# A Mamba and mixture-of-experts layer: some scan inputs made by ScalarE and TensorE, and the gate of the output moved from GpSimd to VectorE

## The chip, the core and the metric

The kernel runs on one core of a Trainium2 chip. The core has five engines, each with an instruction queue of its own that it works through in order: TensorE (PE, matrix products and transposes, which write PSUM), VectorE (DVE), ScalarE (ACT), GpSimd (POOL) and SyncE (SP, which here only issues DMAs). Engines meet at semaphores. The metric is the device time of one execution in microseconds; the time stated for a kernel is the median of several runs.

## The reference

Input x is 4 sequences of 2048 rows of 256. The layer is LayerNorm(x + Mamba(x)), then LayerNorm(x1 + MoE(x1)). The Mamba part runs forwards and backwards over each sequence, with 512 channels and 16 states each:

```python
xn = x * lax.rsqrt(jnp.mean(x * x, axis=-1, keepdims=True) + EPS) * norm_w
xi, z = split(jnp.einsum('bld,ed->ble', xn, in_proj_w))
# for each direction:
xc = silu(causal_dwconv(xi));  dt, Bm, Cm = split(xc @ xproj_w.T)
delta = softplus(dt @ dtproj_w.T + dtproj_b);  A = -exp(A_log)
h = exp(dlt[:, :, None] * A) * h + (dlt * xt)[:, :, None] * bt[:, None, :]
y = einsum('bdn,bn->bd', h, ct) + Dp * xc;  y = y * silu(z)
y = 0.5 * y_f + 0.5 * y_b[:, ::-1]
out = jnp.einsum('bld,ed->ble', y, out_proj_w) + residual
```

The MoE part has 8 true and 2 null experts, softmax routing with the two best of ten, and a 256x256 matrix with a bias for each true expert.

## The kernel before

**Phase one** makes y of both directions. A unit is 1024 positions of one sequence in one direction; there are 16 units, forward and backward mixed. A unit has 64 steps: 4 groups of 128 channels by 16 states n. In step s the recurrence over 1024 positions is one scan instruction on VectorE (`scan`, L876 to L896), state = decay * state + drive, where decay = exp(delta * A) and drive = (delta * xc) * B = dx * B. Around it, for each step:

- *drive*. In 13 of 16 steps PE spreads the row B_n over 128 partitions into the PSUM bank u_ps (`spread`, L470) and VectorE multiplies it by dx in place (L874). In 3 of 16 steps (`POOL_DRIVES`) a DMA brings the row and GpSimd multiplies (L970), and ACT then writes the decay into u_ps (L727).
- *decay*, an exponential of 128x1024 on ACT, made three steps ahead (L706).
- *weigh*, state times the row C_n, on GpSimd (L979), then *reduce*, eight transposes on PE that add up y in PSUM (L488), three steps behind the scan.

Between the steps each engine does the front of later units, at step numbers written in tables (`CONV_AT`, `XI_AT`, `Z_AT` and so on): projection of x to xi and z, convolution (three taps on PE, the fourth on VectorE, L858), the products for B, C and delta, softplus (ACT, GpSimd and the minimum of L865 on VectorE), dx (GpSimd, L962). z goes through one buffer `sz`, gets its SiLU on ACT and is stored. Each group's y goes to memory, in one array for each direction. Two PSUM banks (`work`) serve the front in an order listed beforehand (`bank_order`); PE may not claim a bank until its reader has freed it.

The order is written out by hand: at step s each engine's `unit` function issues its pieces in a fixed order, and an engine that waits holds back all behind it in its queue.

**Phase two** (`experts`) goes through 16 chunks of 512 rows. GpSimd adds both directions' y and multiplies by SiLU(z) (`gate`, L1172 and L1174, a chunk ahead); PE turns the product (L1211), ACT copies it out of PSUM (L1313), PE projects it (L1220); VectorE adds the residual (L1345) and normalizes (L1352 to L1365, the first norm into `v`, the second into `result`). Then come the router, 18 items of expert products on PE through three PSUM banks (L1255 and L1266), and VectorE's weighted adds (L1440, L1448), which free the banks.

## Time and profile before

| what | value |
|---|---|
| median of 3 runs | 4582.76 us (4581.48 to 4583.07) |
| profiled execution: time, span | 4584.0 us, 4581.5 us |
| VectorE busy | 4036.7 us, 88% |
| GpSimd busy | 3522.3 us, 77% |
| TensorE busy, mean granted clock | 3418.9 us, 75%, 0.873 |
| ScalarE busy | 2181.2 us, 48% |

Busy times are sums over the span. Phase one fills some four fifths of it and phase two the rest, and they have different limits, so the views of stretches say more than these shares. A granted clock of 1 is TensorE's upper level of 2.4 GHz; half of it is the lower level, 1.2 GHz, and a number between is the mean over a stretch that saw both.

### The profile page before, as it was taken

What the parts mean: (1) busy time and instruction counts of PE and PEld (TensorE: products, weight loads), DVE (VectorE), ACT (ScalarE), POOL (GpSimd) and SP (SyncE); (2) the same over time, 40 slices, a digit from 0 to 9 for tenths busy, and PEclk for the clock granted to TensorE, in tenths of its full rate; (3) what the DMA queues carried; (4) which work ended last, traced back from release to release, by engine and by line L of the source; (5) the groups of instructions that cost most, each with busy time, mean ns of one, the idle gap of its engine ahead of it and who ended that gap; (6) DMA issues with size and microseconds to landing.
All of it is one profiled execution on the core that took longest, in us unless ns stands there. A gap on an engine that the chain in (4) does not pass through costs nothing. (4 is left out here: it accounts for less than half of the span.)

```text
span 4581.5 us, 44886 instructions
## 1 busy us (share of the span) xinstructions
PE 3418.9 (75%) x14720; PEld 2043.9 (45%) x14720; DVE 4036.7 (88%) x3419; ACT 2181.2 (48%) x2924; POOL 3522.3 (77%) x1573
## 2 busy tenths in 40 slices
PE   7777777777777776777677767767676638888988
PEld 3444444444444444544444444444444435444544
DVE  0899999999999999999999999999999956666666
ACT  4555656555656665665556555555555410000000
POOL 0889998999899989999998999899989952222220
PEclk9888888889888989888898889888887769999999
DMA  4556565656566666666666666565655551221210
GB/s 132 187 186 228 199 221 189 221 197 228 187 226 203 217 201 211 218 208 208 211 211 206 213 204 205 201 204 193 207 183 189 196 203 69 97 87 73 78 73 14
DMA packets 312827, 822.88 MB, mean 180 GB/s; under 512 B 30728, under 2 KB 123408, under 8 KB 304432
## 3 DMA queue, kind: packets, MB, share of 16 engines
q1 hardware_dynamic: 312624, 820.35, 53.2%
q8 instruction: 105, 1.72, 0.2%
q14 instruction: 98, 0.80, 0.1%
HBM read 742.66 MB, written 77.59 MB: 179 GB/s over the span
## 5 line engine op out<-in xcount | busy, mean ns | idle before, releaser
L979 POOL TENSOR_TENSOR state<-state,c_sb 128x1024 f32<-128x1024 f32 x1024 | 2440.9, 2402 | 267.1 <-ACT carry L720 160.9
L488 PEld LDWEIGHTS y_ps<-ident,state 128*128 128x128 f32 x8192 | 1083.6, 157 | 716.1 <-issue 373.4
L488 PE MATMUL y_ps<-ident,state 128*128 128x128 f32 x8192 | 1225.3, 301 | 147.4 <-POOL state L979 100.9
L706 ACT ACTIVATE decay<-delta,neg_a 128x1024 f32<-128x1024 f32 x832 | 946.2, 1139 | 608.7 <-DVE state L895 543.6
L477 PE MATMUL u_ps<-parts,row_sel 128*128 128x512 bf16 x1664 | 580.5, 435 | 805.3 <-DVE state L895 783.4
L874 DVE TENSOR_TENSOR u_ps<-dx,u_ps 128x1024 f32<-128x1024 f32 x832 | 1006.5, 1210 | 20.8 <-PE u_ps L477 20.8
L895 DVE TENSOR_TENSOR_SCAN state<-decay,carry,u_ps 128x1024 f32<-128x1024 f32 x416 | 976.3, 2347 | 14.8
L895 DVE TENSOR_TENSOR_SCAN state<-decay,u_ps 128x1024 f32<-128x1024 f32 x416 | 951.3, 2287 | 14.4
L477 PEld LDWEIGHTS u_ps<-parts,row_sel 128*128 128x128 bf16 x1664 | 116.8, 102 | 1039.6 <-DVE state L895 914.1
L1255 PE MATMUL pE<-w_exp,x1T 128*128 128x512 f32 x1024 | 498.4, 633 | 85.5 <-DVE v L1440 85.5
L1179 POOL TENSOR_SCALAR rs<-mv 128x4 f32<-128x4 f32 x32 | 7.3, 228 | 652.4 <-DVE mv L1356 652.4
L970 POOL TENSOR_TENSOR decay<-decay,dx 128x1024 f32<-128x1024 f32 x192 | 454.3, 2366 | 0.6 <-DMA decay<-bc_rows 0.4
L720 ACT ACTIVATE carry<-state 128x1 f32<-128x1 f32 x512 | 102.1, 199 | 736.5 <-DVE state L895 701.7
L432 PE MATMUL work<-win,tap_diag 128*128 128x512 f32 x768 | 428.9, 647 | 0.0
L1440 DVE SCALAR_TENSOR_TENSOR v<-pE,cw,v 128x256 f32<-128x256 f32 x512 | 247.0, 482 | 125.2 <-PE pE L1255 105.1
L1255 PEld LDWEIGHTS pE<-w_exp,x1T 128*128 128x128 f32 x1024 | 194.9, 201 | 307.3 <-issue 181.3
L727 ACT ACTIVATE u_ps<-delta,neg_a 128x1024 f32<-128x1024 f32 x192 | 213.0, 1110 | 155.6 <-DVE state L895 154.4
L887 DVE TENSOR_TENSOR_SCAN state<-u_ps,decay 128x1024 f32<-128x1024 f32 x96 | 218.0, 2270 | 28.2 <-ACT u_ps L727 28.2
L887 DVE TENSOR_TENSOR_SCAN state<-u_ps,carry,decay 128x1024 f32<-128x1024 f32 x96 | 223.6, 2329 | 20.4 <-ACT u_ps L727 20.4
L466 PE MATMUL work<-rows,w_dt 16*128 16x512 f32 x256 | 214.8, 932 | 0.2 <-ACT parts L660 0.2
L432 PEld LDWEIGHTS work<-win,tap_diag 128*128 128x128 f32 x768 | 153.4, 206 | 64.6 <-issue 23.5
L444 PE MATMUL work<-xc,w_x 128*128 128x512 f32 x256 | 153.4, 711 | 38.5 <-ACT xnT L610 33.6
(116 smaller groups left out, 3411.6 us busy)
## 6 DMA issues: line engine op xcount, KB each, us to landing
c_sb<-bc_rows SPq DMA_DIRECT2D x1024, 512.0 KB, 6.0
decay<-bc_rows SPq DMA_DIRECT2D x192, 512.0 KB, 3.8
y_dir<-ys SPq DMA_DIRECT2D x128, 256.0 KB, 5.8
...
```

The lines of the kernel that those rows point to most:

```text
L432: last = nc.tensor.matmul(bank(key)[:, :], tap_diag[:, d, m, k, :], win[:, h, m, at:at + T], start=(k == 0), stop=(k == PE_TAPS - 1))
L466: nc.tensor.matmul(bank(key)[:, :], w_dt[:, d, m * P:(m + 1) * P], rows[0:RANK, half(h)], start=True, stop=True).then_inc(bank_full[PLACE[ ...
L477: last = nc.tensor.matmul(u_ps[s % 2][:, half(h)], row_sel[:, n:n + 1].to_broadcast([P, P]), parts[:, u % 2, half(h)], start=True, stop=True)
L488: last = nc.tensor.matmul(y_ps[:, k * P:(k + 1) * P], state[:, r % RING, k * P:(k + 1) * P], ident[:, :], is_transpose=True, start=(n == 0 ...
L706: nc.scalar.activation(decay[:, s % DECAYS, :], delta[:, g % 2, :], ACT.Exp, scale=neg_a[:, unit_of(u)[2], m, n:n + 1]).then_inc(decay_rea ...
L874: nc.vector.tensor_tensor(out=u_ps[s % 2][:, :], in0=dx[:, g % 2, :], in1=u_ps[s % 2][:, :], op=ALU.mult).then_inc(drive_done, 1)
L887: nc.vector.tensor_tensor_scan(state[:, s % RING, way], u_ps[s % 2][:, way], decay[:, s % DECAYS, way], first, ALU.mult, ALU.add).then_inc ...
L895: nc.vector.tensor_tensor_scan(state[:, s % RING, way], decay[:, s % DECAYS, way], u_ps[s % 2][:, way], first, ALU.mult, ALU.add).then_inc ...
L970: nc.gpsimd.tensor_tensor(out=decay[:, s % DECAYS, :], in0=decay[:, s % DECAYS, :], in1=dx[:, g % 2, :], op=ALU.mult).then_inc(pool_drive_ ...
L979: nc.gpsimd.tensor_tensor(out=state[:, s % RING, :], in0=state[:, s % RING, :], in1=c_sb[:, s % CRING, :], op=ALU.mult).then_inc(hc_ready, 1)
L1255: last = nc.tensor.matmul(pE[m % BANKS][:, :], x1T[:, slot, k, t * P:(t + 1) * P], w_exp[:, k, e * 2 * DM:(e + 1) * 2 * DM], start=(k == 0 ...
L1440: nc.vector.scalar_tensor_tensor(out=v[:, slot, t, :], in0=pE[m % BANKS][:, (e % 2) * DM:(e % 2 + 1) * DM], scalar=cw[:, slot, t, e:e + 1] ...
```

## The change

Of the 64 steps of a unit, GpSimd now makes the drives of 8 (`POOL_STEPS`, 12 before) and ACT with PE those of 14 (`ACT_STEPS`); VectorE makes the other 42 (52 before). For ACT's, PE transposes dx of a group once (`turn_dx`, ACT copies it to `dxT`) and the rows of B once for each unit (`turn_b`), so that positions lie on partitions and B_n is one number for each partition; ACT scales dx by it in eight pieces (`scale_dx`), and PE turns the pieces back into u_ps (`turn_drive`).

The forward y is stored, and in the backward unit of the same positions loaded and added in PSUM by PE (`add_fwd`), so that one array of y is left. z is stored without its SiLU, in quarters, by way of the xi buffer; it is computed with channels on partitions. x of the first four chunks is loaded at the start.

In phase two GpSimd's gate goes. PE turns y (a chunk ahead), ACT makes SiLU(z), VectorE multiplies the two (`gate`) from PSUM, and PE projects the product without a copy by ACT between. The expert weights have a semaphore of their own.

```diff
-POOL_DRIVES = (2, 5, 13)
+POOL_STEPS = (2, 4, 18, 20, 34, 40, 50, 52)
+ACT_STEPS = (9, 11, 13, 15, 25, 27, 29, 31, 42, 44, 46, 59, 60, 62)
...
+START = (1, 1, 1, 2)
...
+            dxT = sb("dxT", [P, TC])
+            dxs = sb("dxs", [P, 2, TC])
+            bT = sb("bT", [P, 2, TC // P, NS])
...
+            def z_at(q, m):
+
+                if q >= 4:
+                    return io[:, m, :]
+                return (dxs if q % 2 else c_sb)[:, m // 2, half(m % 2)]
...
+                def store_z(q, m):
+
+                    freed(sp, ("z", q, m))
+                    sp.dma_start(z_dram[q, :, m * T:(m + 1) * T], z_at(q, m)).then_inc(z_stored[m], 16)
...
-                def store_z(q):
-
-                    sp.wait_ge(sz_done, q + 1)
-                    sp.dma_start(z_dram[q, :, :], sz[:, :, :].rearrange("p t n -> p (t n)")).then_inc(sz_stored, 16)
...
+                def load_fwd(u, m):
+
+                    b, c, d = unit_of(u)
+                    sp.wait_ge(y_stored, 32 * (CT * forward_unit(u) + m + 1))
+                    k = CT * (u // 4 * 2 + u % 2) + m
+                    wait(sp, fwd_added, 2 * k)
+                    for h in (0, 1):
+                        sp.dma_start(y_fwd[:, half(h)].rearrange("p (t e) -> p t e", e=P),
+                                     y_half[2 * c + h].rearrange("p (t e) -> p t e", e=DI)[:, :, tile(m)]).then_inc(fwd_loaded, 16)
...
+                def turn_dx(g, h):
+
+                    key = ("turn_dx", g, h)
+                    claim(key)
+                    pe.wait_ge(dx_ready, g + 1)
+                    for k in range(TT):
+                        last = nc.tensor.transpose(bank(key)[:, tile(k)], dx[:, g % 2, tile(TT * h + k)], ident[:, :])
+                    last.then_inc(bank_full[PLACE[key] % 2], 1)
+
+                def turn_drive(s):
+
+                    k = act_until(s)
+                    wait(pe, scan_done, s - 1)
+                    pe.wait_ge(scaled, k + 1)
+                    for t in range(TC // P):
+                        last = nc.tensor.transpose(u_ps[s % 2][:, tile(t)], dxs[:, k % 2, tile(t)], ident[:, :])
+                    last.then_inc(act_drive_done, 1)
+
...
+                def add_fwd(u, m, h):
+
+                    k = CT * (u // 4 * 2 + u % 2) + m
+                    pe.wait_ge(fwd_loaded, 32 * (k + 1))
+                    nc.tensor.matmul(y_ps[:, half(h)], ident[:, :], y_fwd[:, half(h)], start=False, stop=False,
+                                     skip_group_check=True).then_inc(fwd_added, 1)
...
-                    if not pool_driven(s):
+                    if act_driven(s):
+                        turn_drive(s)
+                    elif not pool_driven(s):
                         spread(u, j, s)
...
-                def silu_z(q):
-
-                    freed(act, ("z", q, 2))
-                    freed(act, ("z", q, 3))
-                    nc.scalar.activation(sz[:, :, :], sz[:, :, :], ACT.Silu).then_inc(sz_done, 1)
...
+                def dx_taken(g, h):
+
+                    key = ("turn_dx", g, h)
+                    full(act, key)
+                    nc.scalar.activation(dxT[:, half(h)], bank(key)[:, :], ACT.Copy).then_inc(free_sem(key), 1)
+
+                def scale_dx(s):
+
+                    g, n = divmod(s, NS)
+                    u, k = s // SPU, act_until(s)
+                    freed(act, ("turn_dx", g, 0))
+                    freed(act, ("turn_dx", g, 1))
+                    if k < 2:
+                        for m in range(CT):
+                            act.wait_ge(z_stored[m], 64)
+                    freed(act, ("turn_b", u, 0))
+                    wait(act, act_drive_done, k - 1)
+                    for t in range(TC // P):
+                        last = nc.scalar.activation(dxs[:, k % 2, tile(t)], dxT[:, tile(t)], ACT.Copy, scale=bT[:, u % 2, t, n:n + 1])
+                    last.then_inc(scaled, 1)
...
+                    if s + 2 < STEPS and act_driven(s + 2):
+                        scale_dx(s + 2)
...
-                        dve.wait_ge(drive_done, s + 1 - drives_until(s + 1))
-                        dve.wait_ge(decay_ready, s + 1 - drives_until(s + 1))
+                        if act_driven(s):
+                            dve.wait_ge(act_drive_done, act_until(s + 1))
+                        else:
+                            dve.wait_ge(drive_done, s + 1 - pool_until(s + 1) - act_until(s + 1))
+                        dve.wait_ge(decay_ready, s + 1 - pool_until(s + 1))
...
-                    if not pool_driven(s):
+                    if not pool_driven(s) and not act_driven(s):
                         drive(u, j, s)
+                    if s == 2:
...
-                sp.dma_start(w_exp[:, :, e * DM:(e + 1) * DM], expert_w[e].rearrange("(k p) e -> p k e", p=P)).then_inc(w_loaded, 16)
+                sp.dma_start(w_exp[:, :, e * DM:(e + 1) * DM], expert_w[e].rearrange("(k p) e -> p k e", p=P)).then_inc(e_loaded, 16)
...
-            def gate(c, slot):
-
-                pool.wait_ge(in_loaded[slot], loads_of(c, slot))
-                nc.gpsimd.tensor_tensor(out=yf[:, slot, :, :], in0=yf[:, slot, :, :], in1=yb[:, slot, :, :], op=ALU.add).then_inc(summed, 1)
-                pool.wait_ge(summed, c + 1)
-                nc.gpsimd.tensor_tensor(out=yf[:, slot, :, :], in0=yf[:, slot, :, :], in1=sz[:, slot, :, :], op=ALU.mult).then_inc(gated, 1)
-
...
-            def turn(c, slot, t):
-
-                if t == 0:
-                    pe.wait_ge(gated, c + 1)
-                if t > 1:
-                    pe.wait_ge(yT_taken, TT * c + t - 1)
+            def turn(c, slot):
+
+                pe.wait_ge(in_loaded[slot], loads_of(c, slot))
+                wait(pe, x1T_taken, 2 * c)
+                wait(pe, v_ready, 2 * c)
                 for k in range(CT):
-                    last = nc.tensor.transpose(pT[t % 2][:, k * P:(k + 1) * P], yf[:, slot, t, k * P:(k + 1) * P], ident[:, :])
-                last.then_inc(turned, 1)
-
-            def project(c, slot, t):
-
-                if t == 0:
-                    wait(pe, v_ready, 2 * c)
-                pe.wait_ge(yT_taken, TT * c + t + 1)
-                for k in range(CT):
-                    last = nc.tensor.matmul(pO[t // 2][:, (t % 2) * DM:(t % 2 + 1) * DM], yT[:, t, k, :], w_out[:, k, :],
-                                            start=(k == 0), stop=(k == CT - 1))
-                if t % 2:
-                    last.then_inc(proj_ready, 1)
+                    for t in range(TT):
+                        last = nc.tensor.transpose((pT + pO)[k][:, t * P:(t + 1) * P], y[:, slot, t, k * P:(k + 1) * P], ident[:, :])
+                    last.then_inc(turned, 1)
+
+            def project(c):
+
+                pe.wait_ge(gated, CT * (c + 1))
+                for t in range(TT):
+                    for k in range(CT):
+                        last = nc.tensor.matmul(pO[t // 2][:, (t % 2) * DM:(t % 2 + 1) * DM], yg[:, k, t * P:(t + 1) * P], w_out[:, k, :],
+                                                start=(k == 0), stop=(k == CT - 1))
+                    if t % 2:
+                        last.then_inc(proj_ready, 1)
 
...
-                for t in range(TT):
-                    if more:
-                        turn(c + 1, 1 - slot, t)
-                    if t < TT - 1:
-                        pairs(c, slot, 0, range(t, t + 1))
-                    if more and t > 0:
-                        project(c + 1, 1 - slot, t - 1)
                 if more:
-                    project(c + 1, 1 - slot, TT - 1)
-                pairs(c, slot, 0, range(TT - 1, TT))
+                    project(c + 1)
+                pairs(c, slot, 0)
...
+                if exists(c, 2):
+                    turn(c + 2, slot)
                 pairs(c, slot, 3)
                 biases(c, 1)
...
-            pe.wait_ge(w_loaded, 16 * (4 + NE))
             pe.wait_ge(made, 2)
-            turn(0, 0, 0)
-            for t in range(TT):
-                if t + 1 < TT:
-                    turn(0, 0, t + 1)
-                project(0, 0, t)
+            turn(0, 0)
+            pe.wait_ge(w_loaded, 16 * 4)
+            project(0)
             transpose(0, 0)
             router(0, 0)
+            turn(1, 1)
+            pe.wait_ge(e_loaded, 16 * NE)
             run(pe, body)
...
+            def silu(c, slot):
+
+                act.wait_ge(in_loaded[slot], loads_of(c, slot))
+                nc.scalar.activation(z[:, slot, :, :], z[:, slot, :, :], ACT.Silu).then_inc(z_ready, 1)
+                nc.scalar.preload_act_table_set(EXP_AND_LOG)
...
+            def gate(c, slot):
+
+                dve.wait_ge(z_ready, c + 1)
+                for k in range(CT):
+                    dve.wait_ge(turned, CT * c + k + 1)
+                    nc.vector.tensor_tensor(out=yg[:, k, :], in0=z[:, slot, k, :], in1=(pT + pO)[k][:, :], op=ALU.mult).then_inc(gated, 1)
...
+                        gate(c + 2, slot)
```

Line numbers below are those of each kernel's own file. On VectorE, steps 8 to 10 of the first unit (`u_ps1` is the bank of odd steps) read so before:

```order
L865 SCALAR_TENSOR_TENSOR series<-logs,series 128x1024
L874 TENSOR_TENSOR u_ps1<-dx,u_ps1 128x1024
L895 SCALAR_TENSOR_TENSOR state<-decay,u_ps1 128x1024
L858 SCALAR_TENSOR_TENSOR xc<-win,taps,work1 128x512
L874 TENSOR_TENSOR u_ps0<-dx,u_ps0 128x1024
L895 SCALAR_TENSOR_TENSOR state<-decay,u_ps0 128x1024
```

and so now, from the same softplus minimum on:

```order
L1008 SCALAR_TENSOR_TENSOR series<-logs,series 128x1024
L1041 SCALAR_TENSOR_TENSOR state<-decay,u_ps1 128x1024
L1017 TENSOR_TENSOR u_ps0<-dx,u_ps0 128x1024
L1041 SCALAR_TENSOR_TENSOR state<-decay,u_ps0 128x1024
L1001 SCALAR_TENSOR_TENSOR xc<-win,taps,work0 128x512
```

The drive of step 9 (`u_ps1<-dx,u_ps1`) is gone, and its scan follows the minimum at once; step 10 keeps its drive.

On PE, steps 9 and 10 of that unit before (`u_ps` the spread of B, `work` the convolution, `y_ps` the reduction):

```order
L477 MATMUL u_ps1<-parts,row_sel 128x512 x2
L432 MATMUL work1<-win,tap_diag 128x512
L488 MATMUL y_ps<-ident,state 128x128 x8
L477 MATMUL u_ps0<-parts,row_sel 128x512 x2
L432 MATMUL work0<-win,tap_diag 128x512
```

and steps 10 and 11 now, where `u_ps1<-ident,dxs` is the turn of ACT's scaled dx:

```order
L549 MATMUL u_ps0<-parts,row_sel 128x512 x2
L504 MATMUL work0<-win,tap_diag 128x512
L504 MATMUL work1<-win,tap_diag 128x512
L587 MATMUL y_ps<-ident,state 128x128 x8
L577 MATMUL u_ps1<-ident,dxs 128x128 x8
```

Eight transposes stand in an odd step where two spread products stood, behind the reduction of an older state.

On PE, the beginning of a chunk of phase two before (`pT` turned gated y, `pO` the projection of the next chunk, `pE` the expert products of this one):

```order
L1211 MATMUL pT0<-ident2,yf 128x128 x4
L1255 MATMUL pE0<-w_exp,x1T 128x512 x2
L1211 MATMUL pT1<-ident2,yf 128x128 x4
L1255 MATMUL pE1<-w_exp,x1T 128x512 x2
L1220 MATMUL pO0<-w_out,yT 128x256 x4
L1211 MATMUL pT0<-ident2,yf 128x128 x4
L1255 MATMUL pE2<-w_exp,x1T 128x512 x2
L1220 MATMUL pO0<-w_out,yT 128x256 x4
L1211 MATMUL pT1<-ident2,yf 128x128 x4
L1220 MATMUL pO1<-w_out,yT 128x256 x8
L1255 MATMUL pE0<-w_exp,x1T 128x512 x2
```

and now:

```order
L1355 MATMUL pO0<-w_out,yg 128x256 x8
L1355 MATMUL pO1<-w_out,yg 128x256 x8
L1390 MATMUL pE0<-w_exp,x1T 128x512 x2
L1390 MATMUL pE1<-w_exp,x1T 128x512 x2
L1390 MATMUL pE2<-w_exp,x1T 128x512 x2
L1390 MATMUL pE0<-w_exp,x1T 128x512 x2
L1412 MATMUL pT0<-ident2,cw 8x128 x4
```

The whole projection stands ahead of the expert products, and the turns are no longer among them: those of the chunk after the next stand in front of the last quarter's products.

## Rows read from the trace of the kernel before

**Rows 1.** The page's busy times: engine, us, share of the span, instructions.

```profile
PE 3418.9 (75%) x14720; PEld 2043.9 (45%) x14720; DVE 4036.7 (88%) x3419; ACT 2181.2 (48%) x2924; POOL 3522.3 (77%) x1573
```

**Rows 2.** Busy time by stretch, two units of phase one.

```profile
core 0: us, PE busy (x) PEld busy (x) DVE busy (x) ACT busy (x) POOL busy (x), PEclk, DMA share, GB/s
...
1935.00:2160.00 225.00, 166.29 (x770) 100.78 (x771) 218.72 (x129) 134.55 (x207) 206.03 (x91) 0.86 0.63 208
2160.00:2386.00 226.00, 163.04 (x779) 99.95 (x776) 220.67 (x130) 130.93 (x148) 212.68 (x93) 0.89 0.62 213
```

**Rows 3.** Instructions by line, VectorE: busy us, mean ns | idle before, releaser.

```profile
L874 DVE TENSOR_TENSOR u_ps<-dx,u_ps 128x1024 f32<-128x1024 f32 x832 | 1006.5, 1210 | 20.8 <-PE u_ps L477 20.8
...
L865 DVE SCALAR_TENSOR_TENSOR series<-logs,series 128x1024 f32<-128x1024 f32 x64 | 129.4, 2023 | 35.8 <-POOL series L949 35.6
L1365 DVE TENSOR_SCALAR v<-v,mv,rs 128x256 f32<-128x256 f32 x64 | 98.2, 1593 | 1.6 <-POOL rs L1181 1.6
...
L1345 DVE SCALAR_TENSOR_TENSOR v<-xr,pO 128x512 f32<-128x512 f32 x32 | 22.0, 688 | 140.9 <-PE pO L1220 140.9
```

**Rows 4.** Timeline, VectorE in phase one: start us, us, engine, line, operation.

```profile
2002.81 1.21 DVE L874 TENSOR_TENSOR u_ps<-dx,u_ps 128x1024 f32<-128x1024 f32 x1
2004.05 2.29 DVE L895 TENSOR_TENSOR_SCAN state<-decay,u_ps 128x1024 f32<-128x1024 f32 x1
```

**Rows 5.** Instructions by line, GpSimd's drives.

```profile
L970 POOL TENSOR_TENSOR decay<-decay,dx 128x1024 f32<-128x1024 f32 x192 | 454.3, 2366 | 0.6 <-DMA decay<-bc_rows 0.4
```

**Rows 6.** Waits: who waited for whom, us in total, times, longest.

```profile
DVE state L887 <- ACT u_ps L727: 48.6, 15, 3.5
```

**Rows 7.** Timeline, PE at the upper and at the lower clock level.

```profile
2001.11 1.03 PE L488 MATMUL y_ps<-ident,state 128*128 128x128 f32 x8
2001.98 0.59 PE L477 MATMUL u_ps<-parts,row_sel 128*128 128x512 bf16 x2
...
3699.58 1.92 PE L488 MATMUL y_ps<-ident,state 128*128 128x128 f32 x8
3701.29 1.91 PE L496 MATMUL y_ps<-ident,ys 128*128 128x128 f32 x8
```

**Rows 8.** Timeline, ScalarE: a 128x128 operation and a decay.

```profile
39.00 0.30 ACT L806 ACTIVATE neg_a<-neg_a 128x128 f32<-128x128 f32 x1
...
2022.70 1.13 ACT L706 ACTIVATE decay<-delta,neg_a 128x1024 f32<-128x1024 f32 x1
```

**Rows 9.** Timeline, the start, and the first drive and last scan.

```profile
48.34 6.62 PE L417 MATMUL work<-w_in,xnT 128*128 128x512 f32 x8 [6.43 <-ACT sz L626]
...
133.47 1.23 DVE L874 TENSOR_TENSOR u_ps<-dx,u_ps 128x1024 f32<-128x1024 f32 x1 [13.33 <-PE u_ps L477]
...
3712.61 2.35 DVE L895 TENSOR_TENSOR_SCAN state<-decay,carry,u_ps 128x1024 f32<-128x1024 f32 x1
```

**Rows 10.** Timeline, from phase one to phase two, three engines.

```profile
3736.01 4.49 POOL L1172 TENSOR_TENSOR yf<-yf,yb 128x2048 f32<-128x2048 f32 x1 [10.75 <-DMA xr<-in_x]
...
3753.88 1.97 PE L1211 MATMUL pT<-ident,yf 128*128 128x128 f32 x8 [34.47 <-DMA w_exp<-in_expert_w]
...
3769.00 9.80 DVE L1365 TENSOR_SCALAR v<-v,mv,rs 128x256 f32<-128x256 f32 x4 [1.58 <-POOL rs L1181]
...
3803.27 3.42 DVE L1440 SCALAR_TENSOR_TENSOR v<-pE,cw,v 128x256 f32<-128x256 f32 x6
```

**Rows 11.** Timeline, VectorE in phase two: bias add, norm beside GpSimd's gate, norm without, last chunk.

```profile
4088.35 0.69 DVE L1448 TENSOR_TENSOR v<-v,pE 128x512 f32<-128x512 f32 x1
...
4107.36 7.43 DVE L1365 TENSOR_SCALAR v<-v,mv,rs 128x256 f32<-128x256 f32 x4
...
4510.67 1.38 DVE L1365 TENSOR_SCALAR v<-v,mv,rs 128x256 f32<-128x256 f32 x4
...
4544.10 3.42 DVE L1440 SCALAR_TENSOR_TENSOR v<-pE,cw,v 128x256 f32<-128x256 f32 x6
```

**Rows 12.** Timeline, PE's waits in one chunk of phase two.

```profile
4104.33 1.99 PE L1255 MATMUL pE<-w_exp,x1T 128*128 128x512 f32 x4 [3.64 <-DVE v L1440]
...
4115.76 3.46 PE L1255 MATMUL pE<-w_exp,x1T 128*128 128x512 f32 x4 [3.85 <-DVE v L1440]
```

322 lines of the change are left out of this document (188 added, 134 removed).

## The prediction

> **What bounds the kernel now.** The page's busy shares come first [rows 1]: VectorE (DVE) is busy 88% of the span, GpSimd (POOL) and TensorE (PE) about three quarters each. An average over two phases says little, so the next view is the busy time of stretches [rows 2]. Each is about one unit of phase one: of some 225 us VectorE is busy 219 to 221, GpSimd 206 to 213, PE 163 to 166, ScalarE (ACT) 131 to 135. Phase one is a VectorE chain, with GpSimd close behind. It runs from the first drive at 133.47 to the end of the last scan, 3712.61 + 2.35 = 3714.96 [rows 9]: 3581.5 us, or 223.8 for each of 16 units and 3.50 for each of 1024 steps. The reader should see how rarely VectorE waits there: 20.8 us before all 832 drives [rows 3].
>
> Phase two, the last 19% of the span, is different. VectorE waits for PE's projection (140.9 us before 32 residuals [rows 3]), then PE waits for VectorE (3.64 and 3.85 us in one chunk [rows 12]). The two wait in turn, so neither is the bound alone. From the first add of chunk 0 (3803.27 [rows 10]) to that of chunk 15 (4544.10 [rows 11]) a chunk takes 740.8 / 15 = 49.4 us.
>
> **The change, part by part.** The sum starts at the profiled execution's own time of 4584.0 us (span 4581.5, the rest around it); the median of the runs is 1.2 lower, which is taken off at the end.
>
> 1. Drives leave VectorE. Per unit it made 52 of 64 drives, and now 42: 64 less 8 by GpSimd less 14 by ACT. 160 drives go in all. One lasts 1.21 us [rows 3], but its slot, start to start, is 2004.05 - 2002.81 = 1.24 [rows 4]. 160 x 1.24 = **-198 us**. The scans stay, 64 a unit, reading the same PSUM bank whoever filled it. Nothing else is added to VectorE in phase one.
>
> Is something else late then? VectorE needs 223.8 - 12.4 = 211.4 a unit. GpSimd loses 4 drives of 2.37 [rows 5]: from 206 to 213 down to 197 to 203. It stays under VectorE by 4 to 7%, as it does today by 5 to 8. PE gets 14 x 8 transposes in place of 14 pairs of spread matmuls, 40 transposes for dx and B, and in backward units 8 matmuls that add forward y. Eight transposes take 1.98 - 1.11 = 0.87 at the upper clock level [rows 7], a pair of spreads 0.59: 14 x 0.28 + 5 x 0.87 + 4 x 1.0 = 12.3; the last is eight 512-column products, each a pair of instructions at 1.99 / 2 [rows 12], in every second unit. PE's 165 becomes 177 of 211. ACT gets 14 x 8 copies of 128x128; the one such ACTIVATE in the trace took 0.30 [rows 8], so 14 x 2.4 = 34, and some 5 for moving dx out of PSUM, less the SiLU of z and its table loads. 133 becomes about 168. Neither fills the unit.
>
> What can hurt is order, since each engine takes its queue in turn. The scaling for step t is queued on ACT two steps earlier, behind a decay exponential (1.13 [rows 8]) that waits for scan t-3. From the end of that scan: 1.13 + 2.4 + 0.87 = 4.4 us to the transposes' end. VectorE meanwhile has two scans and one drive, 2.3 + 1.2 + 2.3 = 5.8 less overlaps, so 5.6. There is slack of 1.2 us, or of 0.35 where eight transposes take 1.71 as at the lower clock level [rows 7]. Behind a late turn in PE's queue stand the reduction of an older state and the next spread, which GpSimd's and VectorE's next steps need. The trace has no operand made this way; the nearest is the decay that ACT writes for GpSimd's steps. VectorE waited for it 48.6 us in 192 scans [rows 6], 0.25 each, in 15 places, so where ACT has bursts. Ends: 0 and 224 x 0.25 = 57. The ACT steps lie clear of the bursts (SiLU at step 33), so I take the middle, 28. The 64 GpSimd steps that go take 64 x 0.25 = 16 with them. Net **+12**.
>
> 2. Start. PE waits 6.43 us for ACT before the second half of z of chunk 1 [rows 9]; ACT there waits for the store of z of chunk 0 from the one buffer. In the new kernel the first chunks' z lie in buffers of their own and x of four chunks is loaded at once, so this wait goes: **-6**. Ends: +5 (w_in lands behind 1 MB more of x, at the 208 GB/s of [rows 2]) and -10 (the SiLU of three chunks and its table loads go too). Stores of xi and z in quarters are more DMA issues on SP's queue, some ten a unit; SP works through one step in some 3.3 us of which an issue is a fraction, and c is fetched four steps ahead: nothing.
>
> 3. Phase two, between the phases. PE's first transposes wait 34.47 us until 3753.88 for the expert weights [rows 10], since one semaphore covers all loads. Now they need y, z and x alone, which had landed by 3736.01, when GpSimd's gate began [rows 10]: 17.9 earlier. Against that stand SiLU with its table load (3) and a gate on VectorE before the projection: -12 to -15 of it is left. The first norm takes 9.80 there [rows 10], against 1.38 for the same four instructions in a chunk beside which GpSimd has no gate [rows 11]: -8.4. The projection of chunk 1 no longer interleaves with turns and copies in front of the first adds: -7 more. **-30**; ends -20 and -36.
>
> 4. Phase two, each chunk. VectorE's waits for the projection go, about 3 before each residual (140.9 less 46 at the start over 31, [rows 3]), 6.1 a chunk, as turn and gate are done a chunk ahead and the projection is PE's first work. The norm falls from a mean of 1593 ns [rows 3] to 1.38 / 4 = 345: 5.0 a chunk. The gate is added, four 128x512 operations of about 0.69, as the bias add of that size [rows 11]: 2.6 with overlaps. It stands between the adds of the last quarter, where VectorE is behind PE already, so it counts in full. VectorE's side: -6.1 - 5.0 + 2.6 = -8.5. PE's side: it cannot gain more than the 7.5 it waits [rows 12], and the gate gives it a new wait at the end: 7.5 - 2.6 = 4.9. I take 5.6, near the lower, PE's work being the longer: 15 x 5.6 = **-84**; ends -40 and -128.
>
> One rule bears on that norm. The rows show four instructions at 7.43 while GpSimd multiplies and at 1.38 in the chunk without [rows 11]; they do not show why. The Trainium skill ("SBUF — State Buffer", Who interferes with whom) says that VectorE and GpSimd share a port pair under an exclusive lock, that tensor_scalar can contend for it, and that an instruction with at most one SBUF input outside the two-port modes does not. By that rule the norm recovers and the new gate, one input in PSUM, stays at its length; if instead the norm were slow for its place, 14 x 5.0 = 70 us of the sum would be missing. The trace's unhindered chunk agrees with the rule.
>
> Sum: 4584.0 - 198 + 12 - 6 - 30 - 84 = 4278, less 1.2: **4277 us**.
>
> **Rivals.** *GpSimd decides.* If it keeps all the idle time it has (225.6 - 208 = 17.6 a unit, mean of the two kinds of unit), a unit falls by its 4 x 2.37 = 9.5 only: 16 x 9.5 = 152 in place of 186, and the time is 4311. For it: the two engines are only 4 to 7% apart. Against it: it waits for ACT and VectorE there, not they for it. With it goes the one VectorE operation in phase one with both inputs in SBUF, the softplus minimum, 2023 ns in the mean [rows 3]: were each to wait one whole GpSimd operation more, 64 x 2.37 = 151, 4428.
>
> *Phase two gives little.* VectorE's late end, with weights and gate, becomes what PE waits for, and a chunk keeps 47 to 48: 15 x 1.5 to 2.4. Then some 50 us are missing: 4327. For it: PE and VectorE already take turns. Against it: two named waits of 6.1 go.
>
> *Slower: PE at the lower level in the ACT stretches.* In two steps of steps 9 to 15 PE has a turn, a spread, two taps and two reductions. At the lower level these are 1.71 + 1.2 + 2 x 2.0 + 2 x 1.71 = 10.3 us (spread and taps at twice their 0.59 and 1.0) against VectorE's 6.3 with a conv add: 4.0 late per ACT step. 224 x 4.0 = 900: 5180. From 310 / 224 = 1.4 us a step, or in a third of the steps, the change costs time. For it: the clock is not full today (0.86 and 0.89 [rows 2]). Against it: with 177 of 211 us PE has less time to wait than with 165 of 224, and the whole unit, cheap stretches and dear, passes at that clock now.
>
> **How the numbers follow.** Forecast, 4215 to 4300: 0.60. GpSimd decides, with or without the minimum's waits, 4300 to 4430: 0.17. Phase two gives little, 4327: 0.16. Slower: 0.05. Nothing to measure: 0.02. Ends of single terms added up would reach from 4196 to 4405; not all come at once, and the cases above leave about 2 in 10 outside 4215 to 4375. A difference within 0.2% (9 us) counts as no change; the first three cases are all faster by more: faster 0.93, within 0.2% 0.02, slower 0.05.
>
> **What would show it.** Right: VectorE still over 95% busy in a unit of some 212 us; 672 drives on VectorE at 1.21; waits before scans of ACT steps under 0.25 in the mean; the norm at 345 ns; residuals that do not wait; chunks of 44 us; phase two's first transposes near 3736 less phase one's gain. Wrong: scans waiting for the turned drives over 1 us each, the granted clock under 0.8 in a unit, GpSimd over 97% busy with VectorE idle, or chunks of 47 and more with PE idle before the projection.

## The result, and the profile after

The changed kernel takes 4404.48 us in the median (4401.49 to 4413.32, four runs) where the kernel before, beside it, takes 4582.58: a ratio of 0.9615, 95% interval 0.9598 to 0.9632. That is 178 us less. The forecast was 4277, 306 less, and its range ended at 4375.

The profiled execution took 4413.3 us, 8.8 more than the median. Against the profiled 4584.0 of before it falls into these stretches, cut at the same events as in the forecast's sum [rows 9 to 11]:

| stretch | before, us | after, us | change | forecast |
|---|---|---|---|---|
| start to the first drive | 133.5 | 126.6 | -6.9 | -6 |
| phase one, to the end of the last scan | 3581.5 | 3494.0 | -87.5 | -186 |
| from there to the first add | 88.3 | 65.1 | -23.2 | -30 |
| fifteen chunks | 740.8 | 690.1 | -50.7 | -84 |
| the rest | 39.9 | 37.5 | -2.4 | 0 |

Two stretches miss: phase one by 98 us, the chunks by 33. The busy line of the page, and two stretches of about a unit each (us, then busy time of each engine with its instructions, the granted clock, the DMA share, GB/s), answer to [rows 1, 2]:

```profile
PE 3545.5 (80%) x16960; PEld 2278.5 (52%) x16960; DVE 3798.9 (86%) x3323; ACT 2735.0 (62%) x4802; POOL 3247.2 (74%) x1477
```

```profile
563.00:782.00 219.00, 182.38 (x915) 120.58 (x914) 203.16 (x118) 166.50 (x323) 196.70 (x86) 0.86 0.65 213
2000.00:2218.00 218.00, 169.79 (x903) 113.96 (x903) 205.02 (x119) 162.69 (x292) 200.19 (x88) 0.91 0.62 206
```

Each engine does what was forecast: PE 170 to 182 us (177), ACT 163 to 167 (168), GpSimd 197 to 200 (197 to 203), at a clock no lower than before. But the unit is 218 us long and not 212, and VectorE is busy for 93 to 94% of it, not over 95. VectorE waits. Its groups by line, as in [rows 3] (busy us, mean ns | idle before them, and what ended it):

```profile
L1017 DVE TENSOR_TENSOR u_ps<-dx,u_ps 128x1024 f32<-128x1024 f32 x672 | 813.4, 1210 | 154.1 <-PE u_ps L549 154.0
L1030 DVE TENSOR_TENSOR_SCAN state<-u_ps,carry,decay 128x1024 f32<-128x1024 f32 x64 | 149.2, 2332 | 15.0 <-POOL decay L1118 14.9
L1008 DVE SCALAR_TENSOR_TENSOR series<-logs,series 128x1024 f32<-128x1024 f32 x64 | 117.9, 1842 | 42.0 <-POOL series L1097 42.0
...
L1501 DVE TENSOR_SCALAR v<-v,mv,rs 128x256 f32<-128x256 f32 x64 | 22.0, 405 | 1.6 <-POOL rs L1321 1.6
L1474 DVE SCALAR_TENSOR_TENSOR v<-xr,pO 128x512 f32<-128x512 f32 x32 | 20.7, 684 | 43.0 <-issue 24.0 <-PE pO L1355 18.0
```

The 672 drives cost what they should. New is the wait before them, for PE's `spread` (L549): 154.0 us, of which 12.8 are the start; before it was 20.8. The norm (L1501) has its length back, and the residuals (L1474) hardly wait for PE, but five times "issue" stands before them, time in which VectorE waited for nothing that the profile shows.

Where do the 154 us lie? Counting the scans along VectorE's timeline gives the place in the unit: 91.9 us are before the drive of step 37, in 15 of 16 units, 5.4 to 6.5 us each. The kernel before lost 48.6 us at the same step, there for ACT's decay [rows 6]. The other 49 us lie before drives of other steps (21, 45 and 53 above all), at most some 2 us each. Before the scans of steps 2 and 4 VectorE now also waits 22.9 us in all for GpSimd's drives. One of the 15, as three engines' timelines show it (start, length, engine, line, what; idle before, and what ended it):

```profile
1997.23 1.28 ACT L753 ACT_TABLE_LOAD   x1
1998.53 2.19 ACT L753 ACTIVATE xc<-xc,b_conv 128x1024 f32<-128x1024 f32 x2
...
2000.71 2.17 ACT L753 ACTIVATE xc<-xc,b_conv 128x1024 f32<-128x1024 f32 x2
...
2002.99 1.28 ACT L922 ACT_TABLE_LOAD   x1
2004.29 1.15 ACT L847 ACTIVATE decay<-delta,neg_a 128x1024 f32<-128x1024 f32 x1
2005.35 1.00 ACT L853 ACTIVATE ys<-y_ps 128x1024 f32<-128x1024 f32 x1
2006.25 0.59 ACT L823 ACTIVATE dxT<-work 128x512 f32<-128x512 f32 x1
...
2006.89 2.07 PE L538 MATMUL work<-rows,w_dt 16*128 16x512 f32 x2 [5.75 <-ACT dxT L823]
2008.89 3.67 PE L587 MATMUL y_ps<-ident,state 128*128 128x128 f32 x16
2012.36 0.91 PE L549 MATMUL u_ps<-parts,row_sel 128*128 128x512 bf16 x2
...
2004.64 2.29 DVE L1041 TENSOR_TENSOR_SCAN state<-decay,u_ps 128x1024 f32<-128x1024 f32 x1
2013.31 1.23 DVE L1017 TENSOR_TENSOR u_ps<-dx,u_ps 128x1024 f32<-128x1024 f32 x1 [6.37 <-PE u_ps L549]
```

Read it from the end. VectorE's drive waits 6.37 us for the spread at 2012.36. PE is late with it because ahead of it in its queue stands `pre` (L538), which had to claim a work bank that still held the second half of the turned dx. ACT copies that half out (`dx_taken`, L823) at 2006.25, behind 7.1 us of table load, SiLU of xc and table load. Behind its wait PE is slow as well: the granted clock is 0.50 from 2006.9 to 2012.3, the lower level, and from the start of the sixteen transposes (L587) to that of the spread 3.47 us pass, twice the 2 x 0.87 of the upper level [rows 7]. Neither the turned dx nor its copy was there before. Over the whole run PE's groups say the same (before, `pre` waited 0.2 us):

```profile
L538 PE MATMUL work<-rows,w_dt 16*128 16x512 f32 x256 | 215.5, 946 | 95.1 <-ACT dxT L823 94.8
```

The stretch between the phases: last scan, first transposes of phase two, first add of chunk 0, first add of chunk 15 (answering to [rows 9 to 11]):

```profile
3618.21 2.35 DVE L1041 TENSOR_TENSOR_SCAN state<-decay,carry,u_ps 128x1024 f32<-128x1024 f32 x1
...
3639.26 1.94 PE L1347 MATMUL pT<-ident,y 128*128 128x128 f32 x8 [15.14 <-DMA xr<-in_x]
...
3685.70 2.23 DVE L1576 SCALAR_TENSOR_TENSOR v<-pE,cw,v 128x256 f32<-128x256 f32 x4
...
4375.84 4.59 DVE L1576 SCALAR_TENSOR_TENSOR v<-pE,cw,v 128x256 f32<-128x256 f32 x8
```

In phase two the results of chunks leave 43.8 and some 51.3 us apart by turns, five of them long. The end of a chunk of each kind, a long one and a short one:

```profile
3813.74 1.38 DVE L1501 TENSOR_SCALAR result<-v,mv,rs 128x256 f32<-128x256 f32 x4 [1.68 <-POOL rs L1321]
...
3819.93 1.28 DVE L1474 SCALAR_TENSOR_TENSOR v<-xr,pO 128x512 f32<-128x512 f32 x2 [4.81 <-issue]
...
3824.12 3.78 PE L1390 MATMUL pE<-w_exp,x1T 128*128 128x512 f32 x4 [6.49 <-DVE v L1576]
...
3959.98 1.38 DVE L1501 TENSOR_SCALAR result<-v,mv,rs 128x256 f32<-128x256 f32 x4 [1.68 <-POOL rs L1321]
3961.48 1.28 DVE L1474 SCALAR_TENSOR_TENSOR v<-xr,pO 128x512 f32<-128x512 f32 x2
...
3965.67 1.98 PE L1390 MATMUL pE<-w_exp,x1T 128*128 128x512 f32 x4 [2.03 <-DVE v L1576]
```

The long ones are those at whose end VectorE jumps back to the head of the loop over chunk pairs (`run`). VectorE's residual comes 4.81 us late there, PE waits 6.49 us for the adds behind it, and its next four products take 3.78 us, at a granted clock of 0.50, the lower level, instead of 1.98 at 1.00.

### The profile page after: what moved, and what is told of

It is laid out like the page before. It is cut to its first block and busy times, and to the rows that moved or that the text cites. A ratio compares the mean times of both kernels' runs of the same rounds, so it can differ in the third digit from the quotient of the medians.

```text
span 4411.5 us, 52021 instructions
## 1 busy us (share of the span) xinstructions
PE 3545.5 (80%) x16960; PEld 2278.5 (52%) x16960; DVE 3798.9 (86%) x3323; ACT 2735.0 (62%) x4802; POOL 3247.2 (74%) x1477
## 5 line engine op out<-in xcount | busy, mean ns | idle before, releaser
L587 PEld LDWEIGHTS y_ps<-ident,state 128*128 128x128 f32 x8192 | 1061.4, 155 | 600.1 <-issue 337.1
L587 PE MATMUL y_ps<-ident,state 128*128 128x128 f32 x8192 | 1211.8, 299 | 126.9 <-POOL state L1127 124.7
L847 ACT ACTIVATE decay<-delta,neg_a 128x1024 f32<-128x1024 f32 x896 | 1021.8, 1141 | 369.7 <-DVE state L1041 366.9
L1041 DVE TENSOR_TENSOR_SCAN state<-decay,carry,u_ps 128x1024 f32<-128x1024 f32 x448 | 1044.3, 2342 | 12.4
L1041 DVE TENSOR_TENSOR_SCAN state<-decay,u_ps 128x1024 f32<-128x1024 f32 x448 | 1017.9, 2282 | 12.6
L1017 DVE TENSOR_TENSOR u_ps<-dx,u_ps 128x1024 f32<-128x1024 f32 x672 | 813.4, 1210 | 154.1 <-PE u_ps L549 154.0
L549 PE MATMUL u_ps<-parts,row_sel 128*128 128x512 bf16 x1344 | 452.5, 422 | 267.0 <-DVE state L1041 264.5
L837 ACT ACTIVATE dxs<-dxT,bT 128x128 f32<-128x128 f32 x1792 | 544.8, 387 | 0.0
L577 PE MATMUL u_ps<-ident,dxs 128*128 128x128 f32 x1792 | 249.2, 284 | 212.4 <-ACT dxs L837 172.9
L577 PEld LDWEIGHTS u_ps<-ident,dxs 128*128 128x128 f32 x1792 | 202.2, 145 | 256.0 <-DVE state L1041 171.2
L549 PEld LDWEIGHTS u_ps<-parts,row_sel 128*128 128x128 bf16 x1344 | 112.7, 104 | 394.9 <-DVE state L1041 340.9
L1118 POOL TENSOR_TENSOR decay<-decay,dx 128x1024 f32<-128x1024 f32 x128 | 302.9, 2366 | 0.1
L538 PE MATMUL work<-rows,w_dt 16*128 16x512 f32 x256 | 215.5, 946 | 95.1 <-ACT dxT L823 94.8
L489 PE MATMUL work<-xnT,w_in 128*128 128x512 f32 x512 | 241.5, 603 | 7.1 <-ACT xnT L726 7.1
```

What stands on the lines that cost most here:

```text
L549: last = nc.tensor.matmul(u_ps[s % 2][:, half(h)], row_sel[:, n:n + 1].to_broadcast([P, P]), parts[:, u % 2, half(h)], start=True, stop=True)
L577: last = nc.tensor.transpose(u_ps[s % 2][:, tile(t)], dxs[:, k % 2, tile(t)], ident[:, :])
L587: last = nc.tensor.matmul(y_ps[:, k * P:(k + 1) * P], state[:, r % RING, k * P:(k + 1) * P], ident[:, :], is_transpose=True, start=(n == 0 ...
L837: last = nc.scalar.activation(dxs[:, k % 2, tile(t)], dxT[:, tile(t)], ACT.Copy, scale=bT[:, u % 2, t, n:n + 1])
L847: nc.scalar.activation(decay[:, s % DECAYS, :], delta[:, g % 2, :], ACT.Exp, scale=neg_a[:, unit_of(u)[2], m, n:n + 1]).then_inc(decay_rea ...
L1017: nc.vector.tensor_tensor(out=u_ps[s % 2][:, :], in0=dx[:, g % 2, :], in1=u_ps[s % 2][:, :], op=ALU.mult).then_inc(drive_done, 1)
```

## The experiments

All times are medians; the kernel before took 4582.6 to 4584.1 beside them. Three theories for phase one stand in the expectations. A: PE works in order, stands before `pre` for ACT's copy behind the SiLU, and the spread comes late. B: GpSimd, or ACT's long block wherever it stands, is the bound, so that shifting it gains nothing. C: the waits belong to the turned drives. For phase two: VectorE's jump stalls, against causes in transfers or banks; later P: the loop's place in the instruction queue decides.

### Pieces of the third group two steps later

```diff
-START = (1, 1, 1, 2)
+START = (1, 1, 3, 2)
```

> Third number of START 1 -> 3: in each unit the turned dx of the third group, and the product of the fourth group's pre-activation behind it, go to PE and ACT two steps later (dx at steps 35 and 36, pre at 37 and 38), past ACT's SiLU of step 33. Theory A (PE is in order: its second pre of the third group claims a work bank that ACT frees with its copy of the turned dx, this copy stands behind 7.1 us of table load, SiLU and table load, and the spread of step 37 stands behind the pre): VectorE's wait before its drive of step 37 (91.9 us in 15 units, 6.1 each) goes; 70 to 95 us less, about 4320 us; if ACT's late decay takes its place as in the kernel before (48.6 us there), 40 us less, about 4365. Theory B (GpSimd, 199 of 218 us busy in a unit, decides): at most 20 us less, 4385 to 4405. Theory C (the waits belong to the turned drives of ACT): no change, 4404.

Measured: 4431.9 us, 27 more than the changed kernel. No theory had that. PE's groups in this run:

```profile
L587 PE MATMUL y_ps<-ident,state 128*128 128x128 f32 x8192 | 1217.3, 299 | 225.2 <-POOL state L1127 166.2 <-ACT ys L853 57.7
...
L538 PE MATMUL work<-rows,w_dt 16*128 16x512 f32 x256 | 188.6, 835 | 37.2 <-ACT dxT L823 37.2
```

`pre` waits 58 us less, and VectorE's wait at step 37 falls from 91.9 to 47.2 us. But a second wait comes out from under the first: the reduction (L587) waits for ACT's copy of y_ps (`take_y`, L853; 57.7 us, 1.1 before the shift), which stands behind the same SiLU. And what was moved now meets ACT's and PE's other work of steps 38 to 42: VectorE waits 32.0 us at step 39 and 31.0 at step 42, and 46.8 for GpSimd instead of 22.9. So PE stands still for two things that ACT makes behind the SiLU, and moving one of them away is not enough.

### No ACT steps

```diff
-ACT_STEPS = (9, 11, 13, 15, 25, 27, 29, 31, 42, 44, 46, 59, 60, 62)
+ACT_STEPS = ()
```

> ACT_STEPS emptied: VectorE makes the 14 drives of a unit again that ACT and PE made, 896 in all; the turning of dx and its copies by ACT stay. Theory A: the wait at step 37 stays, 6 us in each unit, as it hangs on the turned dx and the pre, not on the turned drives; 224 drives at 1.21 us and 0.03 us around each come back, 278 us, less at most 40 us of short waits that are covered then: 4640 to 4690 us. Theory C (the turned drives cause the waits): the waits of 141 us after the start go with them, 4404 + 278 - 141 = about 4540.

Measured: 4651.34, as theory A said. VectorE makes all 896 drives that GpSimd does not, and the waits are there unchanged:

```profile
L1017 DVE TENSOR_TENSOR u_ps<-dx,u_ps 128x1024 f32<-128x1024 f32 x896 | 1085.5, 1212 | 157.2 <-PE u_ps L549 156.9
```

At step 37 it is 92.5 us. The turned drives themselves are innocent of it. They are worth (4651.3 - 4404.5) / 224 = 1.10 us each, of the 1.24 in the sum, but two other losses differ as well: the 22.9 us of waits for GpSimd's drives at steps 2 and 4 are gone in this run, in which a unit takes VectorE some 234 us and not 218, and the stalls at the jumps of phase two are 1.9 us long instead of 4.8. What costs at step 37 is the preparation: dx turned in work banks that `pre` claims next.

### ACT's SiLU one step later

The SiLU goes behind `take_y` and the second `dx_taken`, both of step 34; the carries saved inside it (a carry is the column of a state at which its scan ends, and from which the same scan goes on in the unit that follows) are then those of one step on.

```diff
-if s > 0 and (s - 1) // SPU % 2 == 0 and j not in (34, 35):
+if s > 0 and (s - 1) // SPU % 2 == 0 and j not in (35, 36):
...
-if j == 33:
+if j == 34:
```

> ACT's SiLU of xc with its two table loads goes from step 33 to step 34, behind take_y and the second copy of the turned dx, and the two saves of carries inside it go one step on; nothing else. Theory A, second form (PE stands still in step 35 and 36 for two things that ACT makes only behind the 7.1 us of SiLU: the work bank of the second turned dx, and y_ps, which the first reduction of the third group overwrites once ACT has copied it): both come before the SiLU now, the wait at step 37 (91.9 us) goes to under 15 us, and 70 to 90 us go: 4315 to 4335 us. What could be late next is PE's claim of the banks for the turned x at step 38, at most 1 us a unit. Theory B (ACT's 7 us must be paid by somebody, wherever it stands, as the run with the third group's pieces two steps later suggests, 4432): no gain, 4400 to 4440, with the wait at steps 38 to 42.

Measured: 4372.0, 32 less; the wait at step 37 falls from 91.9 to 11.1 us, as theory A had it, and all waits for spreads with it:

```profile
L1017 DVE TENSOR_TENSOR u_ps<-dx,u_ps 128x1024 f32<-128x1024 f32 x672 | 813.3, 1210 | 73.1 <-PE u_ps L549 72.8
```

Yet only some 40% of it comes off the median, so theory B has a part. Between the two profiled executions, of which that of the changed kernel is the slowest of four, it is 46 of the 81 us; the waits at step 40 are 20 us and those at step 41 are 11 us longer than before the move. Odd units shrink to about 213.9 us, even ones only to 217. In even units ACT saves the carries that GpSimd needs before it weighs a state. Below, scan 36 of such a unit (the first line) ended at 1975.6, and its carry was saved at 1981.82:

```profile
1973.30 2.29 DVE L1041 TENSOR_TENSOR_SCAN state<-decay,u_ps 128x1024 f32<-128x1024 f32 x1
...
1981.82 0.19 ACT L861 ACTIVATE carry<-state 128x1 f32<-128x1 f32 x1
...
1982.14 4.68 POOL L1127 TENSOR_TENSOR state<-state,c_sb 128x1024 f32<-128x1024 f32 x2 [4.40 <-ACT carry L861]
...
1989.23 2.29 DVE L1030 TENSOR_TENSOR_SCAN state<-u_ps,decay 128x1024 f32<-128x1024 f32 x1 [2.04 <-POOL decay L1118]
```

GpSimd loses 4.40 us, is late with its drive of step 40, and VectorE waits for that.

### SiLU of xc left out

```diff
-last = nc.scalar.activation(xc[:, v % 2, m, :], xc[:, v % 2, m, :], ACT.Silu, bias=b_conv[:, d, m:m + 1])
+last = nc.scalar.activation(xc[:, v % 2, m, :], xc[:, v % 2, m, :], ACT.Identity, bias=b_conv[:, d, m:m + 1])
...
-if v is not None:
-    nc.scalar.preload_act_table_set(EXP_AND_LOG)
```

> The changed kernel, with the SiLU of xc left out in phase one: a plain addition of the bias in its place and no table load behind it, so that ACT's block at step 33 falls from 7.1 us to 4.4. Theory A: the wait of VectorE at step 37 is ACT's block less what covers it, so it falls by the 2.6 us that the two table loads took, from 6.1 to 3.5 us in 15 units: 35 to 42 us less, 4362 to 4370. Theory C (the wait has nothing to do with the block): no change, 4404.

Measured: 4368.5, 36 less, in the range of theory A. The block is 2.6 us shorter in 15 units, 39 us, and the waits for spreads fall by 45:

```profile
L1015 DVE TENSOR_TENSOR u_ps<-dx,u_ps 128x1024 f32<-128x1024 f32 x672 | 813.4, 1210 | 109.6 <-PE u_ps L549 109.3
```

### Two carries saved earlier

On top of the SiLU at step 34:

```diff
-if s > 0 and (s - 1) // SPU % 2 == 0 and j not in (35, 36):
+if s > 0 and (s - 1) // SPU % 2 == 0 and j not in (35, 36, 37, 38):
     save_carry(s - 1)
...
     make_decay(s + AHEAD)
+if u % 2 == 0 and j in (35, 36):
+    save_carry(s + 1)
```

> On top of the SiLU at step 34: in the even units, whose carries ACT saves and GpSimd waits for, the saves of steps 36 and 37 stand in ACT's steps 35 and 36, ahead of what ACT has to catch up with there. Theory A, continued (of the 85 us that the SiLU's move should have given, the even units held back theirs, since GpSimd waits 4.4 us for the save of step 36, comes late to its drive of step 40, and VectorE waits for that and for the product of the soft plus at step 41; odd units take 213.8 us, even ones 217): even units come down to 214 to 215, 8 x 2.5 = 20 us less than with the SiLU's move alone, 4345 to 4357. Theory B (GpSimd's own work of 200 us in 217 is what holds them): no change, 4372.

Measured: 4349.78, 22 less, as theory A continued had it. GpSimd's work is the same to the instruction, so it was its wait for ACT that held the even units. Together with the SiLU's move that makes 55 us that were lost to the order of ACT's queue around one block of 7.1 us.

### Phase two written out, on all engines and on VectorE alone

```diff
-    body(0, 0)
-    with eng.Fori(0, (NCH - 4) // 2) as g:
-        body(2 * g + 1, 1)
-        body(2 * g + 2, 0)
-    for c in (NCH - 3, NCH - 2, NCH - 1):
+    for c in range(NCH):
         body(c, c % 2)
```

> Phase two written out on all engines, sixteen chunks one behind the other, no loop. Theory A (jump: at the loop's end VectorE's first instructions of the next pass come late, 4.8 us of wait for nothing that the profile shows, and PE behind it falls to the lower clock level): the five chunks of 50.9 to 51.7 us become 43.8, 5 x 7.3 = 36 us less, about 4368. Rival (the wait is for a transfer or a bank that falls on every second chunk, whatever the code's form): five long chunks stay, 4404. Second rival (instructions come no faster in a straight line): all chunks grow, 4404 or more.

> Phase two written out on VectorE alone; the other engines keep the loop. If VectorE's own jump is the late one: as with all engines written out, 25 to 36 us less, 4368 to 4380. If it is the jump of PE or of another engine that VectorE waits for: no change, 4404.

Measured: 4369.46 on all engines, 4370.4 on VectorE alone: 35 and 34 us less. So it is VectorE's own jump. At the end of the same chunk as above, with VectorE written out, the residual follows the norm at once:

```profile
3801.31 1.38 DVE L1501 TENSOR_SCALAR result<-v,mv,rs 128x256 f32<-128x256 f32 x4 [1.58 <-POOL rs L1321]
3802.80 1.29 DVE L1474 SCALAR_TENSOR_TENSOR v<-xr,pO 128x512 f32<-128x512 f32 x2
```

> The kernel before with phase two written out on all engines. Theory A (VectorE's late start after the jump is covered there, since VectorE waits 2.6 us for the projection after each chunk anyway): under 10 us less, 4574 to 4584. Rival (the jump costs as much in the kernel before, in what its rows put down to PE): 25 to 36 us less, 4548 to 4558.

The kernel before with phase two written out: 4584.33 beside 4582.85, ratio 1.0005 (0.9995 to 1.0015). Nothing is lost there. That fits a cover, but not quite. At the same jump in the trace of the kernel before VectorE waits 2.56 us for the projection, less than the stall of 4.81:

```profile
3943.83 1.38 DVE L1365 TENSOR_SCALAR result<-v,mv,rs 128x256 f32<-128x256 f32 x4 [1.97 <-POOL rs L1181]
...
3947.78 0.69 DVE L1345 SCALAR_TENSOR_TENSOR v<-xr,pO 128x512 f32<-128x512 f32 x1 [2.56 <-PE pO L1220]
```

So why does the stall not show there?

### Where the loop stands in VectorE's queue

The loops differ in place: in the kernel before VectorE's loop is 332 instructions from place 3923 of its queue, in the changed one 349 from 3778. Instructions that do nothing but add to a spare semaphore, put where VectorE waits at the head of phase two, move it.

```diff
 dve.wait_ge(made, 2)
+for _ in range(145):
+    dve.sem_inc(spare2, 1)
 gate(0, 0)
```

> The changed kernel with the loop of phase two kept, and 145 instructions that do nothing (each adds to a semaphore that nobody reads) in VectorE's queue before the first gate of phase two, where VectorE waits 20.6 us for ACT. They move the loop's 349 instructions from places 3778 to 4126 of VectorE's queue to 3923 to 4271, the place at which the loop of the kernel before stands. Theory P (the Trainium skill, Runtime: NRT & Kernel Launch, Instruction fetch mechanics: instructions come in blocks of 256, two at a time, and a branch to another block waits for a transfer; 3778 to 4126 touches three blocks, 3923 to 4271 two): the stall at the jump goes, 25 to 36 us less, 4368 to 4380. Rival (each jump back costs this on VectorE wherever it stands): no change, 4404.

> The same with 24 such instructions: the loop stands at 3802 to 4150, which still touches three blocks of 256. Theory P: no change, 4400 to 4410, five chunks near 51 us. If it is faster like the run with 145, the block's border is not what decides, or not where the count from the queue's start puts it.

> The changed kernel with 222 such instructions: VectorE's loop at 4000 to 4348 of its queue. The three places so far (3778: stall; 3802 and 3923: none) fit blocks of 256 only if some 38 to 61 instructions that the program does not list stand ahead of it; by that the loop touches three blocks again at 4000, whichever of these numbers it is. Theory P, with this offset: the stall is back, five chunks near 51 us, 4400 to 4412 (some 3 us for the added instructions themselves). Rival (any added instruction cures it, or the stall at 3778 had another cause): 4366 to 4375.

Measured: 4370.84 with 145 (loop from 3923), 4366.37 with 24 (from 3802), 4399.69 with 222 (from 4000). Residuals of the run with 24 and of that with 222:

```profile
L1474 DVE SCALAR_TENSOR_TENSOR v<-xr,pO 128x512 f32<-128x512 f32 x32 | 20.7, 684 | 19.0 <-PE pO L1355 17.8
```

```profile
L1474 DVE SCALAR_TENSOR_TENSOR v<-xr,pO 128x512 f32<-128x512 f32 x32 | 20.7, 684 | 28.8 <-PE pO L1355 18.3 <-issue 9.5
```

The place decides: the same loop stalls from 3778, not from 3802 and 3923, and again from 4000. The run without ACT steps, whose loop stands from 4002, stalls like that from 4000 (9.2 us in five waits). The run with 24 missed its expectation, as the blocks were counted from the first listed instruction; with some 38 to 61 unlisted ones ahead all four places fit, and that the stall would be back at the fourth was forecast from the other three. Its size was not: 4.8 us each from 3778, 9.5 / 5 = 1.9 from 4000, with chunks of 51.3 and 48.2 us. So 4399.69 comes close to the forecast in part by luck: some 10 us of it lie ahead of the first gate, where the 222 instructions hold VectorE for 30.8 us, longer than the wait of 20.6 that they were to fill.

What VectorE waits for stands in the profile as transfers of instructions (queue q14: packets, MB, share of 16 engines' span), here of the changed kernel, of the run with 24 and of that with 222:

```profile
q14 instruction: 141, 1.16, 0.1%
...
q14 instruction: 116, 0.95, 0.1%
...
q14 instruction: 143, 1.17, 0.1%
```

Some 25 transfers, five for each jump back, come and go with the stall, and the trace has the time of each. From 3778 two run one behind the other ahead of the late residual shown above, from 3814.97 to 3815.51, when the norm ends, and from 3818.09 to 3818.40; the residual starts at 3819.93. From 4000 one runs ahead of the residual of the same chunk, from 3814.62 to 3815.02, and the residual starts at 3816.67. In all ten stalls of these two runs VectorE goes on 1.5 to 1.7 us after the second of the two, or the one, has ended. So 4.8 us fit two transfers in a row, and 1.9 us one. Why the first place needs two was not looked for, and the size of a block is not settled by the places: blocks of 128, three of them held, fit the four as well, with 45 to 61 instructions ahead.

> The kernel before with 120 such instructions in VectorE's queue ahead of the first residual of phase two: its loop of 332 instructions goes from 3923 to 4254 (two blocks of 256) to 4043 to 4374 (three). Theory P: the jump now stalls as in the changed kernel, 4.8 us of which 2.6 were waited for the projection anyway, and PE behind it falls to the lower clock level: 2.2 to 5 us in each of five passes, 4593 to 4610. Rival (each jump back costs the same wherever it stands and is covered by the wait for the projection): 4583.

> The kernel before with 77 such instructions, its loop of 332 at 4000 to 4331, by the same offset in three blocks. Theory P: a stall of 4.8 us of which 2.6 were waited anyway, with PE at the lower level behind it: 2.2 to 5 us in each of five passes, 4593 to 4610. If the jump back is covered in the kernel before: 4583.

The kernel before with 120 and 77 such instructions: 4582.58 and 4582.92, no change, against both expectations. The first has 99 transfers on q14, the kernel before 98: nothing more is fetched. Its expectation counted from the first listed instruction; with 53 to 61 unlisted ones ahead its loop from 4043 touches two blocks and not three. The second has 123, so there the jump does fetch, and the fetch is covered. At the second jump back a transfer runs from 4044.46 to 4045.02, and the residual starts at 4047.39, 2.78 us after the norm, when the projection is there, just as in the kernel before. A stall of 1.9 us, as the changed kernel has from the same 4000, disappears under this wait; whether the kernel before would show one of 4.8 was not found out.

### The three together

> The SiLU of xc at step 34 and phase two written out, together. If the two losses are independent: the gain of the SiLU's move alone plus 35 us; 4280 to 4300 by theory A, about 4370 by theory B.

> The SiLU at step 34, the two saves of carries earlier, and phase two written out: the three together. If they are independent, 4308 to 4320 by theory A, 4335 by theory B.

> As the three together, and PE makes the first reduction of a group in the step in which its state is weighed, not one step later together with the second. VectorE still waits some 1 us at the sixth step of each group (positions 5, 21, 37 and 45 or 53, 47 us in all with the SiLU at step 34), where two reductions stand ahead of PE's spread. If the second reduction is the cause, 20 to 40 us less than with the three together, about 4285; if PE then stands before the first reduction for ACT's copy of y_ps instead, no change or up to 40 us more.

Measured: 4335.43 with the SiLU's move and phase two written out, 4316.71 with the carries as well, a ratio of 0.9419 (0.9403 to 0.9435): 88 us faster than the changed kernel and 267 faster than the kernel before. The savings add up: 35 + 32 + 22 = 89, for 88 measured. The single reduction brought nothing, 4319.96; the short waits at the sixth step of a group have another cause, which was not looked for further. VectorE's waits for spreads in the fastest version:

```profile
L1019 DVE TENSOR_TENSOR u_ps<-dx,u_ps 128x1024 f32<-128x1024 f32 x672 | 813.5, 1211 | 78.0 <-PE u_ps L549 78.0
```

14.2 of the 78.0 are the start. The other 64 us are spread over the 16 units. All of VectorE's waits in phase one behind the start are 110 us here, 51 more than the 59 of the kernel before; 40 us still part this version from the forecast.

## Why the prediction was right, and where it was wrong

**Drives and engines' work (-198): right in size.** 672 drives at 1210 ns, PE, ACT and GpSimd as forecast. The scans of ACT steps hardly wait, as the slack of 0.35 to 1.2 us said.

**The waits (+12, ends net -16 to 41): wrong, the step that failed most.** Phase one fell by 87.5 where the drives alone give 198, so the term measured about +110 in the profiled execution. By the traces VectorE's waits in phase one behind the start went from 59 us to 176: at step 37 from 48.6 to 91.9, before its other drives from 7 to 49, before the scans of steps 2 and 4 from next to nothing to 25, most of it for GpSimd. The experiments show the cause of the first; that of the short waits stays open, save that those at steps 2 and 4 go with the ACT steps. At step 37 two things went wrong. The price was a mean, 48.6 us over 192 scans, though the text said itself that it lay in 15 places: it was 3.2 us at step 37 of a unit, behind the SiLU. And "the ACT steps lie clear of the bursts" looked at the turned drives only. The other half of the change, turning dx and copying it out, was counted as 5 us of ACT's time and some transposes, without asking what it is queued behind and who claims its bank next. It puts ACT's copy behind the SiLU and PE's `pre` behind the copy, in an engine that works in order, with VectorE's spread behind that. The question the forecast did ask of a late turn ("behind it in PE's queue stand the reduction and the next spread") was the right one, at the wrong instruction.

**Start (-6): right**, -6.9. **Between the phases (-30): -23.2**, within its ends. The first transposes came at 3639.26, against 3736.01 less the 94.4 gained by then, 3641.6. What missed is the last term, -7 for the projection of chunk 1: from the end of the first norm to the first add 27.0 us pass, and before the change 24.5. The norm's recovery came as the rule of the Trainium skill ("SBUF — State Buffer", Who interferes with whom) and the trace's unhindered chunk had it: 4 in 1.37 to 1.38 us.

**Chunks (-84): -50.7, within its ends, but for a reason that was not among them.** Where VectorE does not jump, 43.8 to 43.9 us lie between the results of two chunks (once 45.5, and 39.7 before the last, which prepares no next one), against the 49.4 - 5.6 = 43.8 of the forecast. Five intervals carry the stall, 7.5 us each with what follows it on PE. The sum removed VectorE's wait for the projection and did not ask what else could be late at that place. From the trace of before it could not be read; a rule that bears on it could have been weighed. The Trainium skill ("Runtime: NRT & Kernel Launch", Instruction fetch mechanics) says that instructions come in sequential blocks of 256, two held at a time, and that a taken branch to a block that is not among these waits for a fetch. The runs agree: the place of the loop in the queue switches the stall and some 25 transfers of instructions on and off. Its 4.8 and 1.9 us are theirs.

**Rivals.** *GpSimd decides* (4311): not in the changed kernel, where it waits for ACT's carries and VectorE waits 22.9 us for its drives; with the SiLU moved it held the even units, through those carries, 22 us. (Its idle time by [rows 2] is 16.1 us a unit and not 17.6, which the 4311 does not use.) The minimum got shorter, 1842 ns for 2023. *Phase two gives little* (4327): 33 us are missing there, by the jump and not by a late end. *Lower clock*: refuted, 0.900 in the mean against 0.873.

**The range.** The ends of the single terms add up to 4195 and 4371, not to 4196 and 4405. The measured 4404.5 lies above them all, so no choice within the terms' own ends would have reached it.
